# Compares that read spread indices straight from PSUM instead of a copy in SBUF

## The diff under test

In the first tile nothing changes. In later tiles ScalarE's copy of `ps_i` is left out, and so is its second place in SBUF; VectorE's compares read `ps_i` itself and wait for the spreading matmul. The matmul that overwrites `ps_i` waits until all compares of the pair before have been made, where it waited for the copy.

```diff
-        spread = [a.rearrange("p (h s) -> p h s", h=2) for a in (work[:, 0:2 * TILE], staging[:, 2 * STAGE - 2 * TILE:])]
+        spread = work[:, 0:2 * TILE].rearrange("p (h s) -> p h s", h=2)
...
-                if before > 0:
+                if 0 < before <= LB:
                     pe.wait_ge(spread_out, before)
+                elif before > LB:
+
+                    pe.wait_ge(onehot_made, before * UNITS)
...
-                if (t, pair) == (1, 0):
-                    act.wait_ge(lo_made, W2 + 1)
-                nc.scalar.copy(spread[min(t, 1)], ps_i[:]).then_inc(spread_out, 1)
+                nc.scalar.copy(spread, ps_i[:]).then_inc(spread_out, 1)
...
-            take_spread(1, 0)
             gram_out(0, 0)
             block_out(0, turned_block(1, 0))
-            take_spread(1, 1)
-            take_spread(1, 2)
...
                 if t >= 2:
-                    take_spread(t, 1)
                     block_out(t, 0)
                     layer_out(t - 2, M1 + M2)
                 block_out(t, turned_block(0, 0))
                 if t >= 2:
-                    take_spread(t, 2)
                     block_out(t, 1)
...
-                take_spread(t, 3)
                 block_out(t, 2)
                 block_out(t, turned_block(0, 2))
-                take_spread(t, 4)
...
-                if t + 1 < tiles:
-                    take_spread(t + 1, 0)
...
                 if n == 0:
-                    dve.wait_ge(spread_out, unit_number(t, pair) + 1)
+                    dve.wait_ge(spread_out if t == 0 else ids_spread, unit_number(t, pair) + 1)
...
-                    last = nc.vector.tensor_scalar(onehot[:, unit % RING, c, :, :], spread[min(t, 1)],
+                    last = nc.vector.tensor_scalar(onehot[:, unit % RING, c, :, :], spread if t == 0 else ps_i[:],
                                                    rown_sb[:, chunk:chunk + 1], None, ALU.is_equal)
```

## The program it belongs to

```python
e = jnp.stack([tbl_0[ids[:, 0]], ..., tbl_25[ids[:, 25]]], axis=1)      # 2048 x 26 x 128
sd = jnp.einsum('bfd,bd->bf', e, dense)
ss = jnp.einsum('bfd,bgd->bfg', e, e)
z = jnp.concatenate([dense, sd, ss[:, iu, ju]], axis=1)                 # iu, ju: i < j
h = jnp.concatenate([z, dense], axis=1)                                 # 2048 x 607
h = jnp.maximum(h @ W_top1 + b_top1, 0.0)                               # 512
h = jnp.maximum(h @ W_top2 + b_top2, 0.0)                               # 256
y = h @ W_top3
```

## Where the time went without the edit

| | before |
|---|---|
| time, median of 3 runs | 392.01 us (391.68 to 394.29) |
| time of the profiled execution | 394.46 us |
| its span | 392.6 us |
| TensorE matmul busy | 351.7 us (90%) |
| VectorE busy | 218.7 us (56%) |
| ScalarE busy | 137.9 us (35%) |
| GpSimd busy | 275.5 us (70%) |
| mean granted TensorE clock | 0.956 |
| chain that ended last: TensorE, GpSimd | 70%, 20% |

### Its profile

How to read it: one execution, slowest core, us unless ns; L and a number is a source line. 1 busy time by engine, 2 the same in 40 slices (tenths; PEclk the granted TensorE clock), 3 DMA queues, 4 the chain that set the end, 5 groups by cost and what they waited for, 6 DMA issues and landing times.

```text
span 392.6 us, 14031 instructions
## 1 busy us (share of the span) xinstructions
PE 351.7 (90%) x6264; PEld 315.9 (80%) x6264; DVE 218.7 (56%) x458; ACT 137.9 (35%) x254; POOL 275.5 (70%) x260
## 2 busy tenths in 40 slices
PE   0799795799699999999999999999999999999546
PEld 0688594698589998899989998999889897999445
DVE  4699644474257643784468555764388345853112
ACT  3464404044122443243433342244334333234213
POOL 5898877877777777777777777777777777771000
PEclk9999788599899999999999999999999999999959
DMA  5965423422143222612252224322251224320210
GB/s 176 276 186 184 115 65 95 133 63 57 50 143 91 62 58 58 179 48 65 56 154 74 63 58 141 92 67 57 53 182 48 63 58 141 88 53 25 93 40 0
DMA packets 31951, 36.41 MB, mean 93 GB/s; under 512 B 7228, under 2 KB 27412, under 8 KB 31892
## 3 DMA queue, kind: packets, MB, share of 16 engines
q0 software_dynamic: 8192, 16.79, 16.4%
q1 hardware_dynamic: 21511, 18.03, 14.8%
q10 hardware_dynamic: 2189, 0.70, 0.7%
HBM read 28.42 MB, written 7.09 MB: 90 GB/s over the span
## 4 chain that ended last, share of the span: by engine, by line
PE 70%; POOL 20%; issue 6%; DMA 3%; ACT 0%; ACTq 0%; DVE 0%; POOLq 0%; SPq 0%
POOL rows L337 20%; PE ps_v L380 16%; PE ps_v L382 14%; PE ps_g L413 11%; PE ps_h L428 8%; PE ps_v L396 6%; PE ps_h L429 6%; PE ps_i L356 3%; PE ps_h L445 3%; PE ps_h L461 2%; DMA grams_out<-work 1%; PE ps_h L468 1%; PE ps_h L437 1%; DMA work<-grams_out 1%; DMA rows<-in_tbl,idx 1%
## 5 line engine op out<-in xcount | busy, mean ns | idle before, releaser
L337 POOL DMA_INDIRECT rows<-in_tbl,idx x256 | 275.2, 1075 | 80.3 <-issue 76.5
L380 PE MATMUL ps_v<-onehot,table_hi 128*128 128x256 f32 x608 | 151.9, 290 | 0.8 <-DVE onehot L731 0.8
L382 PE MATMUL ps_v<-onehot,table_lo 128*128 128x256 f32 x608 | 147.8, 284 | 0.0
L731 DVE TENSOR_SCALAR onehot<-staging,rown_sb 128x512 fp32r<-128x512 f32 x280 | 126.8, 505 | 31.8 <-PE ps_v L382 27.0
L380 PEld LDWEIGHTS ps_v<-onehot,table_hi 128*128 128x128 f32 x608 | 117.3, 193 | 8.7 <-issue 7.9
L382 PEld LDWEIGHTS ps_v<-onehot,table_lo 128*128 128x128 f32 x608 | 117.4, 193 | 0.0
L567 ACT COPY vectors<-ps_v 128x512 f32<-128x512 f32 x70 | 43.7, 638 | 128.6 <-PE ps_v L382 107.7
L413 PE MATMUL ps_g<-vectors 128*32 128x27 f32 x4096 | 56.6, 198 | 7.6 <-issue 6.1
L413 PEld LDWEIGHTS ps_g<-vectors 128*32 128x32 f32 x4096 | 47.5, 113 | 18.8 <-issue 10.0
L775 DVE TENSOR_TENSOR r_lo<-work,r_hi 128x256 fp32r<-128x256 f32 x32 | 13.6, 426 | 66.6 <-ACT r_hi L596 66.6
L396 PE MATMUL ps_v<-eye_sb,rows 128*128 128x128 f32 x256 | 39.4, 288 | 9.2 <-DMA rows<-in_tbl,idx 9.0
(11 more groups left out here) (54 smaller groups left out, 323.0 us busy)
## 6 DMA issues: line engine op xcount, KB each, us to landing
grams_out<-work SPq DMA_DIRECT2D x8, 864.0 KB, 4.5
rows<-in_tbl,idx POOLq DMA_INDIRECT x256
staging<-in_small_tables SPq DMA_DIRECT2D x14, 256.0 KB, 3.3
work<-in_small_tables SPq DMA_DIRECT2D x6, 256.0 KB, 4.2
x<-in_dense SPq DMA_DIRECT2D x6, 128.0 KB, 2.3
work<-grams_out SPq DMA_DIRECT2D x8, 78.0 KB
staging<-in_w SPq DMA_DIRECT2D x2, 256.0 KB, 3.8
work<-in_w_dense SPq DMA_DIRECT2D x2, 256.0 KB, 3.2
```

Source lines behind the costliest of these rows:

```text
L337: nc.gpsimd.indirect_dma_start(rows[u][:, v, :], None, tables[f], bass.IndirectOffsetOnAxis(ap=idx[:, t, u, f:f + 1], axis=0),).then_inc(r ...
L380: nc.tensor.matmul(to, table_hi[:, l, chunk, :], a, start=chunk == 0 and h == 0, stop=False, skip_group_check=True)
L382: last = nc.tensor.matmul(to, table_lo[:, l, chunk, :], a, start=False, stop=chunk == CHUNKS - 1, skip_group_check=True)
L731: last = nc.vector.tensor_scalar(onehot[:, unit % RING, c, :, :], spread[min(t, 1)], rown_sb[:, chunk:chunk + 1], None, ALU.is_equal)
```

## Timing with the edit

The edit cost 10.9% of the run time.

The changed kernel took 435.72 us (434.16 to 438.39, four runs) beside 393.15 us (391.68 to 394.47, four runs) for the kernel before: a ratio of 1.1091, 95% interval 1.1016 to 1.1166. The profiled execution took 435.33 us, its span is 433.5 us, 40.9 more than before, at a mean granted clock of 0.952.

A forecast was written before the change was run, and what follows sets the result against it. TensorE was taken to bound the kernel in the steady tiles. Six tiles add 36.6 us and the second tile 2.3, giving 431 us; less 2 for hidden waits, 429 us, range 411 to 438.

The forecast's parts named there:

- are not on the path: ScalarE's 35 copies, 20.4 us in all, go away but do not bound the kernel, so nothing is won.
- A compare out of PSUM comes every 0.65 us: VectorE's compares of 512 columns, reading PSUM instead of SBUF, come every 0.65 us, not every 0.44.
- 7.0 us: One pair's turn: first compare 1.71 us after the spreading matmul, eight compares 5.2, signal perhaps 0.1; 4.69 or 5.49 before.
- adds 1.5, 2.3 and 2.3 us in a tile: Time the longer turns add in each of six tiles, 36.6 us in all; the fifth look-up has no matmul ahead.
- 2.3 us in the second tile: Time added in the second tile, on top of the six tiles' 36.6 us.
- 2 for waits that the gathers hide early on: 2 us taken off the sum, for early waits hidden by the gathers.
- The case in which the kernel ends not slower: Compares keep today's pace; ScalarE's free time offsets the order's cost, about 7 us: 391 us; faster 0.02, within 1% 0.03.

## Afterwards

### Why the prediction was nearly right

The forecast was 429 us, range 411 to 438, slower by over 1% with a chance of 0.95; the measured time is 435.72 us, 10.9% slower. Its main cause is a loop between two engines. There is one PSUM bank for the indices; TensorE's matmul that refills it waits for all eight compares of a pair, which out of PSUM take 5.36 us, and VectorE's next compares wait for that matmul and for the first unit of the look-up, 1.8 us. That is 7.15 us a pair where it was 4.7 to 5.5, and TensorE, which was busy without a pause in the steady tiles, now waits 40.2 us in all ahead of that matmul. It takes both halves: with the late release alone and compares from SBUF the kernel took 402.66 us beside 393.49 for the kernel before, with slow compares and two banks for the indices in turn 397.31 us beside 395.13 for the kernel before with as few banks left for the vectors; about 9 and 2 us, where the change cost 42.6. Over the five tiles from the third tile's second pair to the last tile's, the late release alone adds 8.5 us to 213.4, the slow compares alone 3.7 to 216.4, the change 39.0.

Point by point:

- That ScalarE's copies "are not on the path" held. ScalarE's busy time fell by 18.4 us; it had been rounded to 0% of the chain that ended last, and the kernel with two index banks, which has no copies after the first tile either, gained no time.
- "A compare out of PSUM comes every 0.65 us": eight took 5.36 us, of which the last takes 0.74, so one came every 0.66. In part this is luck: the estimate leaned on a copy out of PSUM, whose 686 ns were 57 ns less than the compare's 743.
- A turn of the loop of "7.0 us", which "adds 1.5, 2.3 and 2.3 us in a tile": 7.15 us a turn, and waits of 1.59, 2.26 and 2.36 us in a tile whose clock did not fall. Over six tiles the 18 waits sum to 33.1 us (36.6 forecast), since where the clock fell the look-up was slower and the wait behind it shorter.
- 2.3 us in the second tile, less "2 for waits that the gathers hide early on": these two terms were mis-sized. The look-ups of the second tile's pairs met three waits, of 2.48, 1.14 and 3.49 us, 7.1 in all; only one such turn, of 2.3, had been counted. Against them the transposes waited 6.2 us less, not 2. The three waits in TensorE's timeline of the changed kernel:

```profile
48.84 0.50 PE L359 MATMUL ps_i<-ids_row,pick 10*128 10x512 f32 x1 [2.48 <-DVE onehot L723]
...
56.41 0.49 PE L359 MATMUL ps_i<-ids_row,pick 10*128 10x512 f32 x1 [1.14 <-DVE onehot L723]
...
77.59 0.49 PE L359 MATMUL ps_i<-ids_row,pick 10*128 10x512 f32 x1 [3.49 <-DVE onehot L723]
```

- Missing from the sum: the clock. It fell where TensorE had begun to wait, and TensorE's matmuls were busy 7.1 us longer. This is a net figure (the rows are below): 11.1 us more in the five tiles, 1.1 more behind them, and 5.1 less ahead of them, where the kernel before had the lower clock.
- The case in which the kernel ends not slower put the price of the late release alone at 7 us; it measured 9.2 us (interval 1.8 to 17.9, the ratio's bounds times 393.49). The case needed compares at the pace before, and they were 47% slower (743 against 505 ns).

By terms, against a rise of the span by 40.9 us: 33.1 + 7.1 of waits + 7.1 of clock - 6.2 of transposes = 41.1, where the forecast had 36.6 + 2.3 - 2 = 36.9. The mechanism and its main term held; the other terms missed by 4 to 7 us each and partly cancel, so that the total came so near is in part luck.

The clock: these are busy times by stretch (start:end, length, busy us of TensorE's matmuls, its weight loads, VectorE, ScalarE and GpSimd, granted clock, DMA share, GB/s). First all that lies ahead of the third tile's second pair, and the five tiles from there to the last tile's second pair, of the kernel before:

```profile
0.00:112.77 112.77, 85.83 (x1492) 76.29 (x1492) 63.69 (x127) 39.85 (x62) 87.75 (x78) 0.89 0.44 124
112.77:326.16 213.39, 211.98 (x3923) 191.20 (x3916) 128.06 (x276) 77.34 (x150) 164.62 (x161) 1.00 0.31 85
```

The same of the changed kernel:

```profile
0.00:108.18 108.18, 80.74 (x1492) 72.33 (x1492) 75.26 (x127) 36.76 (x56) 83.39 (x77) 0.97 0.47 129
108.18:360.52 252.34, 223.12 (x3922) 200.65 (x3916) 171.93 (x275) 64.39 (x125) 163.29 (x171) 0.96 0.27 74
```

Now two single tiles of the changed kernel:

```profile
160.01:208.96 48.95, 42.71 (x793) 38.31 (x784) 33.87 (x55) 12.90 (x25) 30.80 (x33) 1.00 0.28 74
208.96:259.78 50.82, 45.82 (x789) 41.41 (x783) 34.65 (x56) 12.89 (x25) 31.22 (x33) 0.93 0.26 72
```

And inside the second of them, the two stretches at the lower clock:

```profile
217.90:221.40 3.50, 3.50 (x19) 3.50 (x18) 3.20 (x5) 0.00 (x0) 2.72 (x3) 0.51 0.35 96
...
231.60:235.10 3.50, 3.50 (x19) 3.50 (x18) 1.72 (x3) 0.49 (x1) 0.00 (x0) 0.51 0.00 0
```

The same two tiles of the kernel before:

```profile
155.90:198.03 42.13, 42.12 (x793) 38.00 (x784) 25.12 (x55) 15.54 (x30) 32.44 (x32) 1.00 0.31 85
198.03:240.50 42.47, 42.46 (x792) 38.29 (x784) 25.87 (x56) 15.52 (x30) 32.96 (x32) 1.00 0.30 85
```

In the tile at full clock, 2.4 GHz, the change costs 48.95 - 42.13 = 6.82 us: its three waits (6.21) and 0.6 us of matmul time. In the other, where the granted clock was 0.51 (its 1.2 GHz level) for two stretches of 3.5 us, each a little after a wait of TensorE, it costs 50.82 - 42.47 = 8.35. Of the 11.1 us of matmul time in five tiles, then, about 3 (five times 0.6) are not the clock's, by my estimate. When in the changed kernel the spreading matmul was moved behind the first unit of the look-up, which shortens the loop to 5.95 us, the kernel took 409.85 us. TensorE waits 1.05 us at most in such a tile, the clock held, and each tile took the same:

```profile
154.03:199.29 45.26, 42.80 (x784) 38.59 (x783) 33.97 (x55) 12.99 (x25) 33.36 (x35) 1.00 0.30 85
199.29:244.57 45.28, 42.81 (x784) 38.47 (x783) 34.20 (x56) 12.99 (x25) 31.02 (x32) 1.00 0.28 80
```

So that move gave back 20.8 us of waits ahead of the spreading matmul (40.2 to 19.4) and 7.9 us of matmul time (358.8 to 350.9). That waits bring the clock down is argued from where it falls in these traces; no run held the waits and changed the clock, and one of the tiles with all three waits kept the full clock.

### What to carry to other kernels

A copy out of PSUM on an idle engine can be worth its time twice: it sets the bank free early, and the engine that reads the copy eight times reads it faster. Before a copy is left out, count who holds the bank and until when, and write the loop down (refill, first use, all reads, release); if its length exceeds what the busiest engine needs for a turn, the busiest engine will wait. Two slow-downs that each hide in slack (9 and 2 us here) can cost several times their sum (42.6) once they lie on one loop, and a second bank breaks it, while a later place for the refill only shortens it (25.9 of the 42.6 us came back).

### What the runs showed of the hardware

A compare of 128x512 fp32 took 505 ns from SBUF and 743 from PSUM, by the means of 280; from SBUF they range from 466 to 728 ns with a median of 481, from PSUM from 734 to 753. The Trainium skill, "VectorE: DVE Perf Modes", section "Why PSUM operands drop a tier", says that VectorE's doubled fp32 rate needs both of its SBUF read ports, while PSUM has one, so that an fp32 operand from PSUM goes at the single rate. The trace agrees: from SBUF a 128x256 product with a scalar for each partition takes 354 ns and a 128x512 compare 481 (medians in the kernel before), about two columns a ns, and from PSUM a copy of 128x432 takes 602 ns and one of 128x512 683 (means in the kernel after), about one.

Not expected: GpSimd's gathers became faster. Their groups, by the page of each kernel, first of the kernel before, then of the kernel after, of the kernel before with the late release alone, and of the changed kernel with two index banks:

```profile
L337 POOL DMA_INDIRECT rows<-in_tbl,idx x256 | 275.2, 1075 | 80.3 <-issue 76.5
```

```profile
L337 POOL DMA_INDIRECT rows<-in_tbl,idx x256 | 259.4, 1013 | 117.6 <-issue 76.4
```

```profile
L337 POOL DMA_INDIRECT rows<-in_tbl,idx x256 | 274.6, 1073 | 80.2 <-issue 76.8
```

```profile
L337 POOL DMA_INDIRECT rows<-in_tbl,idx x256 | 258.4, 1009 | 83.8 <-issue 76.5
```

With the other two runs, the three kernels that compare from SBUF have 1062 to 1075 ns a gather, the three that compare from PSUM 1002 to 1013. The difference lies where the two engines meet. In the kernel before, of the gathers behind the first tile's, the 136 that overlap a compare took 1070 ns in the mean and 69 of them over 1 us, the 88 that overlap none 964 ns and 6 over 1 us; in the kernel after, the 145 that overlap a compare took 952 ns and 4 of them over 1 us. What this is worth in time is not shown. TensorE's spreading matmul of the third tile's second pair starts at 105.19 to 108.18 us in the three kernels that compare from PSUM and at 109.17 to 112.77 in the others, but the granted clock ahead of it differs too (0.97 against 0.89 to 0.94). The Trainium skill, "SBUF — State Buffer", section "Who interferes with whom", says that VectorE in a mode that uses both ports shuts GpSimd out of the pair that they share, and outside such modes, with one SBUF input at most, does not. The trace agrees in direction: 275.2 - 259.4 = 15.8 us over 256 gathers. That the gathers slow down beside compares from SBUF is shown by the overlap; that the ports are the reason is not.
